# Middle norms moved to GpSimd, the last two sequences scaled singly, q copied in pairs, five more warming matmuls, new orders on all engines

## The chip, the cores and the metric

The kernel runs on one Trainium2 chip, the same program on all 8 of its cores, each on its own eighth of the 64 sequences. There is no traffic between cores. The metric is the device time in microseconds (us) of the slowest core. Engine names in profile rows: PE is TensorE's matmul, PEld its weight load, DVE is VectorE, ACT is ScalarE, POOL is GpSimd, SP is SyncE.

## The reference, cut to what matters

The input x is (64, 128, 256): 64 sequences of 128 tokens. The computation is one block:

- xn = layernorm(x); q = xn, k = v = ctx. An mLSTM cell with 8 heads of 32: gates from [q, k, v] (input gate and log-sigmoid of the forget gate, cumulative sum along the sequence), a decay matrix D = exp(log_D - rowmax), C = (q k^T / sqrt(32)) * D, a normaliser max(|row sum|, exp(-rowmax)), h = C v / normaliser, then a layernorm of h with a learned scale, added to x.
- A feed-forward part on layernorm(x): activations quantised per token to 8 bits, weights to -1, 0, 1; hidden = 256 -> 1024; a depthwise convolution of three taps along the tokens; silu; per-token quantisation again; 1024 -> 256; added to x.

The "middle norm" of this text is the layernorm between the two parts: (mid - mean) * rstd for each token.

## The kernel before

Each core has 8 sequences, i = 0 to 7, with tokens on the 128 partitions. There are no loops over hardware tiles in the usual sense: every engine has its own straight list of calls, written out by hand, and each call waits on semaphores for what it reads. An engine runs its list strictly in order, so a call that waits holds everything behind it.

Head. SyncE loads x and ctx in two groups of four sequences, then the weights. GpSimd builds the identity matrices in `first_constants` (L1080 to L1087), and raises `idents`; it then clears half of `q_heads` with one memset (`clear_heads`, L1098). TensorE runs `keep_warm(WARM)`, 14 matmuls of 128x128 on the identity, whose results nobody reads (each is two records in the profile, L357); they wait for `idents`. Then come the gate weights (`turn_gate_weights`) and the transposes `turn_qk(u)` of ctx (u = 0, 1, 4, 5) and of the normed x (u = 2, 3, 6, 7; two sequences each), which ScalarE copies to SBUF (`copy_qk`), and the gate matmuls `gate(u)`. ScalarE's `spread_heads(i)` copies q of one sequence into a block layout by four activations of 32x256 (L800).

Cell, for each sequence i and half c of the heads: `exponents` (TensorE), `decays` (ScalarE exp, L851), `score` (TensorE), `weigh` (VectorE, product of score and decay, L1322), `values` (TensorE), and on VectorE `row_sum`, `normaliser`, `inverse`, `cell_rows`, `cell_stats`, `cell_moments`, `weigh_cell`. The end of the cell, `finish_cell`, is GpSimd's for i = 0 to 4 and VectorE's for i = 5 to 7.

Middle. VectorE takes the statistics (`mid_stats`, `mid_moments(p)` for a pair p of sequences). GpSimd's `rstd_mid(p)` makes rstd with a small add (L1110) and a pow (L1111), and per sequence an offset `off3` = -mean*rstd (L1144, 128x1). ScalarE's `norm_mid(i)` (L856, 128x256) writes xn = mid*rstd + off3. VectorE's `max_mid(p)` waits for both norms of a pair; then come `scale_mid`, ScalarE's `quantise_mid`, VectorE's `dequantise_mid`, ScalarE's `high`, GpSimd's `low`, TensorE's `turn_ffn_in` and ScalarE's `copy_xt`.

Weights meanwhile: `sum_weights`, `round_weights` (ScalarE, 1 to 2 us each), `cut_weights` (VectorE, L1263, 128x2048), `turn_weights` and `copy_weights`.

Feed-forward, in three batches q of sequences 0-3, 4-5 and 6-7, eight chunks c each: `hidden(q, c)` on TensorE, `middle_tap` and `right_part` on ScalarE, `left_tap` and `right_tap` on VectorE (L1430, L1437), `add_right` on GpSimd, `turn_hidden`, `silu`, VectorE's `token_max` (L1444, over two sequences, 128x1024) and `token_scale`, GpSimd's `quantise` (L1165), `turn_back`, `round_back`, `ffn_out` and VectorE's `finish` (L1468). SyncE stores the result.

## Time and profile before

| what | value |
|---|---|
| time, median of 3 runs | 112.4 us (112.22 to 113.39) |
| profiled execution, its own time | 113.05 us |
| span of its slowest core (core 5) | 111.3 us |
| spans of the other cores | 108.0, 108.8, 110.3, 109.0, 109.2, 109.2, 109.3 us (cores 0 to 4, 6, 7) |
| mean granted TensorE clock | 0.985 on cores 2 and 5, 0.999 or 1.0 on the others |
| busy share of the span on core 5 | PE 88%, ACT 85%, DVE 79%, POOL 47% |

The span runs from the first to the last instruction of a core; the profiled execution's time has 1.75 us around it. A busy share is an average over stages with different limits, so it has to be read by stretches. A busy PE is not PE at its peak, since matmuls are pipelined.

### The profile page before, as it was taken

The page shows a single profiled execution, that of the slowest core. Times are in us where ns is not written, and L with a number is a line of the kernel's source. Part 1 is how long each engine was busy: PE and PEld are TensorE (multiplying, and loading weights), DVE is VectorE, ACT ScalarE, POOL GpSimd, SP SyncE. Part 2 cuts the span into 40 slices and gives each one's busy share as a digit, 9 for nine tenths or more (in the row PEclk, how much of TensorE's full clock was granted, in tenths as well). Part 3 has the DMA queues.
Part 4 walks back from the last instruction along what each step waited for, and adds up shares of the span by engine and source line. Part 5 has one row for each costly group of instructions (what it writes and reads, how often), then busy time and mean ns, then how long its engine had stood idle before and what let it go on. Part 6 is the DMA issues. An engine that isn't in the chain of part 4 may idle for free.

```text
span 111.3 us, 2147 instructions; the slowest of 8 cores (108.0 to 111.3 us)
## 1 busy us (share of the span) xinstructions
PE 98.2 (88%) x693; PEld 70.8 (64%) x693; DVE 87.6 (79%) x242; ACT 94.7 (85%) x185; POOL 52.6 (47%) x97
## 2 busy tenths in 40 slices
PE   0993999999999999999999798878998799988890
PEld 0982878685568759476758383336775677776770
DVE  1606742974898989978989999999999999999241
ACT  0771689997979999999999999999999999996650
POOL 7905254000002784888675820848226825770700
PEclk9998599999999999999999999999999999999999
DMA  2879998100000000000000000000000000002222
GB/s 22 187 174 303 346 323 218 12 1 3 1 3 6 3 2 6 0 3 0 0 0 0 0 9 0 0 0 0 0 6 0 0 0 3 0 6 94 94 92 96
DMA packets 7186, 5.60 MB, mean 50 GB/s; under 512 B 2680, under 2 KB 6904, under 8 KB 7176
## 3 DMA queue, kind: packets, MB, share of 16 engines
q1 hardware_dynamic: 7072, 5.43, 17.3%
q10 hardware_dynamic: 104, 0.05, 0.5%
q8 instruction: 5, 0.08, 0.3%
q14 instruction: 5, 0.04, 0.1%
HBM read 4.39 MB, written 1.05 MB: 49 GB/s over the span
## 4 chain that ended last, share of the span: by engine, by line
ACT 38%; PE 34%; issue 9%; DMA 8%; DVE 6%; POOL 2%; SPq 0%; ACTq 0%
DMA ctx_rows<-in_ctx 8%; ACT q_heads L800 6%; ACT hid L884 5%; ACT decay L851 5%; PE bank L588 4%; ACT tok L901 4%; PE hidden L534 4%; PE bank L409 4%; PE hidden L409 4%; PE bank L571 3%; ACT xn L856 3%; ACT xn L862 2%; PE bank L395 2%; ACT w1t L844 2%; PE score L395 2%
## 5 line engine op out<-in xcount | busy, mean ns | idle before, releaser
L486 PE MATMUL score<-q_heads,qk 128*128 128x512 f32 x32 | 16.7, 614 | 0.0
L500 PEld LDWEIGHTS bank<-vals,cmat 128*128 128x128 f32 x128 | 15.3, 192 | 0.8 <-issue 0.2
L500 PE MATMUL bank<-vals,cmat 128*128 128x33 f32 x128 | 15.1, 273 | 0.0
L1110 POOL TENSOR_SCALAR ve<-mv 128x1 f32<-128x1 f32 (+2 forms) x14 | 3.3, 235 | 24.5 <-DVE mv L1366 19.9
L534 PE MATMUL hidden<-xt,w1t 128*128 128x256 f16 (+1 forms) x64 | 12.0, 312 | 1.7 <-DVE hid L1437 0.9
L800 ACT ACTIVATE q_heads<-qk 32x256 f32<-32x256 f32 x32 | 13.1, 411 | 0.3
L1322 DVE SCALAR_TENSOR_TENSOR cmat<-score,decay 128x512 f32<-128x512 f32 x16 | 10.8, 680 | 2.4 <-ACT decay L851 2.0
L1165 POOL TENSOR_SCALAR tok<-tok,q 128x1024 f32<-128x1024 f32 x8 | 8.9, 1122 | 6.5 <-DVE q L1455 6.5
L884 ACT ACTIVATE hid<-hidden,conv_bias,tap 128x256 f32<-128x256 f32 (+1 forms) x16 | 11.1, 715 | 0.2 <-PE hidden L534 0.2
L910 ACT ACTIVATE hq<-bank 128x512 f16<-128x512 f16 x16 | 9.5, 654 | 2.0 <-PE bank L571 1.9
L1111 POOL TENSOR_TENSOR rs<-ve,half_neg 128x1 f32<-128x1 f32 (+2 forms) x14 | 10.0, 712 | 1.2
L1160 POOL TENSOR_TENSOR hid<-hid,right 128x254 f32<-128x254 f32 (+1 forms) x9 | 7.2, 798 | 6.2 <-DVE hid L1430 6.2
L534 PEld LDWEIGHTS hidden<-xt,w1t 128*128 128x128 f16 x64 | 5.7, 98 | 6.8 <-issue 3.2
L1444 DVE TENSOR_REDUCE mx<-tok 128x2 f32<-128x1024 f32 x8 | 9.7, 1210 | 0.0
L1430 DVE SCALAR_TENSOR_TENSOR hid<-hidden,tap,hid 128x254 f32<-128x254 f32 (+1 forms) x16 | 9.0, 573 | 0.2 <-ACT right L892 0.2
L1150 POOL TENSOR_TENSOR halves<-xn,halves 128x256 f16<-128x256 f32 x8 | 5.3, 671 | 7.7 <-ACT halves L867 7.7
L357 PE MATMUL bank<-ident_f 128*128 128x128 f32 x28 | 5.2, 371 | 2.9 <-POOL ident_h L1086 2.9
L357 PEld LDWEIGHTS bank<-ident_f 128*128 128x128 f32 x28 | 5.0, 283 | 2.9 <-POOL ident_h L1086 2.9
L588 PE MATMUL bank<-w2t,hq 128*128 128x256 f16 x48 | 6.2, 273 | 0.3 <-ACT hq L910 0.2
L534 PE MATMUL score<-xt,w1t 128*128 128x256 f16 (+1 forms) x32 | 5.7, 299 | 1.0 <-DVE hid L1437 0.6
L486 PEld LDWEIGHTS score<-q_heads,qk 128*128 128x128 f32 x32 | 5.3, 191 | 1.6 <-issue 1.0
L571 PE MATMUL bank<-ident_h,tok 128*128 128x128 f16 x64 | 5.6, 218 | 0.6 <-ACT hq L910 0.6
(154 smaller groups left out, 257.9 us busy)
## 6 DMA issues: line engine op xcount, KB each, us to landing
x_in<-in_x SPq DMA_DIRECT2D x2, 512.0 KB, 9.1
ctx_rows<-in_ctx SPq DMA_DIRECT2D x2, 512.0 KB, 10.5
hid<-in_w SPq DMA_DIRECT2D x1, 1024.0 KB, 13.3
hid<-in_w SPq DMA_DIRECT2D x2, 512.0 KB, 10.8
out<-mid SPq DMA_DIRECT2D x2, 256.0 KB, 2.1
out<-mid SPq DMA_DIRECT2D x4, 128.0 KB, 1.7
keys<-parts SPq DMA_DIRECT2D x18, 2.0 KB
ln_row<-in_ln_scale SPq DMA_DIRECT2D x1, 128.0 KB, 7.5
```

What stands on the lines that cost most here:

```text
L357: pe.matmul(to, ident_f[:], ident_f[:], start=True, stop=True)
L486: pe.matmul(b_score[:, c, :], qk[:, i, KC + c, :], q_heads[:, i % RING, c].rearrange("p r s -> p (r s)"), start=True, stop=True).then_inc( ...
L500: mm = pe.matmul(b_cell[:, CELL * h:CELL * (h + 1)], cmat[:, i % 2, h // HALF, h % HALF, :], vals[:, i, h, :], start=True, stop=True)
L534: mm = pe.matmul(chunk_bank(q, c), w1t[:, k % KC, c * P:(c + 1) * P], xt[:, g, k, at], start=k == 0, stop=k == 2 * KC - 1)
L588: mm = pe.matmul(out_bank[n], hq[:, c, i * S:(i + 1) * S], w2t[:, c, :], start=c == 0 and not second, stop=c == HC - 1 and not first)
L800: ins = act.activation(q_heads[rows, i % RING, :, r, :], qk[rows, i, 0:KC, :], ACT.Copy)
L884: act.activation(chunk(q, c), chunk_bank(q, c), ACT.Identity, bias=conv_bias[:, c:c + 1], scale=tap[:, c, 1:2]).then_inc(mid_tap, 1)
L910: act.activation(hq[:, half * HC // 2:(half + 1) * HC // 2, i * S:(i + 1) * S], back_bank[half][:].bitcast(F16)[:, 0:4 * P].rearrange("p ( ...
L1111: return pool.tensor_tensor(rs[:, lo:lo + n], ve[:, lo:lo + n], half_neg[:, 0:n], ALU.pow)
L1322: dve.scalar_tensor_tensor(out=cmat[:, i % 2, c], in0=b_score[:, c, :].rearrange("p (r s) -> p r s", r=HALF), scalar=DH ** -0.5, in1=decay ...
L1430: dve.scalar_tensor_tensor(out=t[:, :, 1:], in0=h[:, :, :S - 1], scalar=tap[:, c, 0:1], in1=t[:, :, 1:], op0=ALU.mult, op1=ALU.add).then_i ...
L1444: dve.tensor_reduce(mx4[:, g, at:at + 2, half], tok[:, at:at + 2, half * HID // 2:(half + 1) * HID // 2], AX.X, ALU.max, apply_absolute_va ...
```

## The change

- `norm_mid` and `off3` go. GpSimd's `rstd_mid(p)` now makes the norm itself, one tensor_scalar of 128x256 per sequence with two per-partition scalars, (mid - mean) * rstd, instead of the 128x1 offset.
- `spread_heads(i, n)` copies n sequences at once: single for i = 0 and 1, pairs for 2-3, 4-5 and 6-7.
- `token_max` and `token_scale` go by the list `SCALED`: pairs for 0 to 5, single for 6 and 7.
- `WARM` goes from 14 to 19.
- All four compute engines have a new order. On GpSimd the memset `clear_heads` comes ahead of `first_constants`, and `copy_vals` ahead of `rstd_x`. On TensorE `turn_qk(4)` and `turn_qk(5)` come ahead of `gate(2)`. On ScalarE `sum_weights(0)` goes behind the first `decays` and `log_sigmoid(1)` and `floor_of(0)` ahead of them.
- In the new VectorE order there stand, between `mid_moments(p)` and `max_mid(p)`: for p = 0, inverse(2), cell_rows(2), weigh(3,1), cut_weights(0), cell_stats(2), cell_moments(2), weigh(4,0); for p = 1, cell_rows(4), cell_stats(4), weigh(5,1), cell_moments(4), weigh(6,0), weigh_cell(4); for p = 2, weigh(7,1), left_tap(0,0), right_tap(0,0), row_sum(7); for p = 3, left_tap(0,7), right_tap(0,6), right_tap(0,7), left_tap(1,0).

```diff
@@ constants @@
-    WARM = 14
+    WARM = 19
...
-        off3 = sb("off3", [P, B], F32)
...
-        rstd3 = sem("rstd3")
...
-        MAXIMA = [(i // 2, half) for seqs in FFN for half in range(2) for i in seqs[::2]]
+        SCALED = ((0, 1), (2, 3), (4, 5), (6,), (7,))
+        SCALE_OF = {n: k for k, seqs in enumerate(SCALED) for n in seqs}
+        MAXIMA = [(k, half) for seqs in FFN for half in range(2) for k in range(len(SCALED)) if SCALED[k][0] in seqs]
...
@@ TensorE order @@
             turn_qk(2)
             turn_qk(3)
+            turn_qk(4)
+            turn_qk(5)
             gate(2)
             gate(3)
-            turn_qk(4)
-            turn_qk(5)
             score(0, 0)
-            score(0, 1)
+            gate(4)
             turn_qk(6)
-            gate(4)
             turn_qk(7)
             gate(5)
             gate(6)
+            gate(7)
             exponents(0, 0)
+            turn_floor(0)
             exponents(0, 1)
-            gate(7)
+            score(0, 1)
             exponents(1, 0)
-            turn_floor(0)
-            score(1, 0)
             exponents(1, 1)
             values(0)
+            score(1, 0)
             score(1, 1)
             exponents(2, 0)
-            score(2, 0)
             exponents(2, 1)
             values(1)
...
             turn_back(3, 1)
+            turn_back(4, 0)
             turn_hidden(6, 1)
             turn_hidden(7, 1)
+            turn_back(4, 1)
             ffn_out(2)
-            turn_back(4, 0)
             ffn_out(3)
-            turn_back(4, 1)
             turn_back(5, 0)
             turn_back(5, 1)
-            ffn_out(4)
             turn_back(6, 0)
             turn_back(6, 1)
+            ffn_out(4)
+            turn_back(7, 0)
             ffn_out(5)
-            turn_back(7, 0)
             turn_back(7, 1)
             ffn_out(6)
...
@@ ScalarE @@
-            def spread_heads(i):
+            def spread_heads(i, n):
 
                 act.wait_ge(qk_ready, UNIT.index((False, i // 2)) + 1)
                 if i == 0:
                     act.wait_ge(zeroed, 2)
                 if i >= RING:
-                    act.wait_ge(scores, 2 * (i - RING) + 2)
+                    act.wait_ge(scores, 2 * (i + n - 1 - RING) + 2)
+                at = i % RING
                 for r in range(HALF):
                     rows = slice(DH * r, DH * (r + 1))
-                    ins = act.activation(q_heads[rows, i % RING, :, r, :], qk[rows, i, 0:KC, :], ACT.Copy)
-                ins.then_inc(q_ready, 1)
+                    ins = act.activation(q_heads[rows, at:at + n, :, r, :], qk[rows, i:i + n, 0:KC, :], ACT.Copy)
+                ins.then_inc(q_ready, n)
...
-            def norm_mid(i):
-
-                act.wait_ge(rstd3, i // 2 + 1)
-                act.activation(xn[:, i, :], mid[:, i, :], ACT.Identity, bias=off3[:, i:i + 1],
-                               scale=rs3[:, i:i + 1]).then_inc(normed3, 1)
-
...
-            spread_heads(0)
+            spread_heads(0, 1)
+            copy_qk(4)
             log_sigmoid(0)
-            copy_qk(4)
             copy_qk(5)
-            spread_heads(1)
             copy_qk(6)
-            sum_weights(0)
             copy_qk(7)
+            spread_heads(1, 1)
+            floor_of(0)
+            log_sigmoid(1)
             decays(0, 0)
             decays(0, 1)
-            floor_of(0)
-            log_sigmoid(1)
+            sum_weights(0)
             decays(1, 0)
-            spread_heads(2)
+            decays(1, 1)
+            spread_heads(2, 2)
             sum_weights(1)
-            floor_of(1)
-            decays(1, 1)
+            sum_weights(2)
             decays(2, 0)
-            spread_heads(3)
             decays(2, 1)
-            sum_weights(2)
-            spread_heads(4)
+            spread_heads(4, 2)
             decays(3, 0)
+            decays(3, 1)
             round_weights(0)
-            decays(3, 1)
-            spread_heads(5)
-            spread_heads(6)
+            round_weights(1)
             decays(4, 0)
             copy_weights(0, 0)
+            copy_weights(0, 1)
             decays(4, 1)
-            round_weights(1)
-            spread_heads(7)
+            spread_heads(6, 2)
+            floor_of(1)
             decays(5, 0)
-            decays(5, 1)
-            copy_weights(0, 1)
-            norm_mid(0)
...
@@ GpSimd @@
                 for i in (2 * p, 2 * p + 1):
-                    ins = pool.tensor_scalar(off3[:, i:i + 1], mv3[:, i, 0:1], rs3[:, i:i + 1], -1.0, ALU.mult, ALU.mult)
-                ins.then_inc(rstd3, 1)
+                    pool.tensor_scalar(xn[:, i, :], mid[:, i, :], mv3[:, i, 0:1], rs3[:, i:i + 1], ALU.subtract,
+                                       ALU.mult).then_inc(normed3, 1)
...
+            clear_heads()
             first_constants()
-            clear_heads()
             more_constants()
             gate_weights()
+            copy_vals(0)
             rstd_x(0)
+            copy_vals(1)
             rstd_x(1)
-            copy_vals(0)
             finish_cell(0)
-            copy_vals(1)
             finish_cell(1)
+            rstd_mid(0)
             finish_cell(2)
             finish_cell(3)
-            rstd_mid(0)
+            low(0)
             rstd_mid(1)
+            low(1)
             finish_cell(4)
-            low(0)
-            rstd_cell(5)
-            low(1)
             low(2)
             low(3)
+            rstd_cell(5)
+            rstd_cell(6)
             rstd_mid(2)
-            rstd_cell(6)
-            low(4)
             add_right(0, 1)
             rstd_cell(7)
+            low(4)
+            low(5)
             add_right(0, 3)
...
@@ VectorE @@
-            def token_max(p, half):
-
-                g, at = p // 2, p % 2 * 2
-                dve.wait_ge(silu_done, TURNS.index((2 * p + 1, half)) + 1)
-                dve.tensor_reduce(mx4[:, g, at:at + 2, half],
-                                  tok[:, at:at + 2, half * HID // 2:(half + 1) * HID // 2], AX.X, ALU.max,
+            def token_max(k, half):
+
+                first, n = SCALED[k][0], len(SCALED[k])
+                g, at = first // SEQS, first % SEQS
+                dve.wait_ge(silu_done, TURNS.index((SCALED[k][-1], half)) + 1)
+                dve.tensor_reduce(mx4[:, g, at:at + n, half],
+                                  tok[:, at:at + n, half * HID // 2:(half + 1) * HID // 2], AX.X, ALU.max,
                                   apply_absolute_value=True).then_inc(absmax, 1)
 
-            def token_scale(p):
-
-                pair = slice(2 * p, 2 * p + 2)
-                at = p % 2 * 2
-                dve.wait_ge(absmax, MAXIMA.index((p, 1)) + 1)
-                step(dve.tensor_reduce(top4[:, pair], mx4[:, p // 2, at:at + 2, :], AX.X, ALU.max))
+            def token_scale(k):
+
+                first, n = SCALED[k][0], len(SCALED[k])
+                g, at = first // SEQS, first % SEQS
+                pair = slice(first, first + n)
+                dve.wait_ge(absmax, MAXIMA.index((k, 1)) + 1)
...
+            make_selectors()
             clear()
-            make_selectors()
             stats_x(0)
             norm_x(0)
             norm_x(1)
...
             norm_x(3)
             stats_x(1)
             norm_x(4)
+            norm_x(5)
             gate_min(0)
-            norm_x(5)
+            norm_x(6)
+            norm_x(7)
             gate_sums(0)
-            norm_x(6)
             gate_max(0)
-            norm_x(7)
             gate_parts(0)
             floor_logs(0)
             spread_parts(0, 0)
             spread_parts(0, 1)
+            gate_min(1)
+            gate_sums(1)
             weigh(0, 0)
+            gate_max(1)
+            floor_rows(0)
             weigh(0, 1)
-            gate_min(1)
-            floor_rows(0)
-            gate_sums(1)
-            gate_max(1)
-            weigh(1, 0)
             gate_parts(1)
             row_sum(0)
-            floor_logs(1)
             normaliser(0)
+            spread_parts(1, 0)
...
             token_max(3, 0)
+            token_max(4, 0)
             token_max(3, 1)
+            token_max(4, 1)
             token_scale(3)
+            token_scale(4)
```

## Rows read from the trace of the kernel before

**Rows 1.** Windows of core 5: stretch, length, busy us by engine (instructions), clock, DMA.

```profile
26.40:66.10 39.70, 39.07 (x253) 26.77 (x254) 36.22 (x109) 38.05 (x78) 22.41 (x44) 1.00 0.01 2
66.10:99.50 33.40, 29.69 (x231) 20.04 (x231) 32.83 (x81) 33.07 (x69) 18.43 (x25) 1.00 0.01 1
...
103.00:111.30 8.30, 5.18 (x52) 4.12 (x52) 2.51 (x6) 3.42 (x7) 1.87 (x2) 1.00 0.27 95
```

**Rows 2.** Timeline of core 0: start us, length us, engine, line, operation, tiles, count.

```profile
2.95 5.20 PE L357 MATMUL bank<-ident_f 128*128 128x128 f32 x28 [2.95 <-POOL ident_h L1086]
...
11.73 0.66 PE L395 MATMUL bank<-ident_f,xn 128*128 128x128 f32 x4
...
105.40 0.48 DVE L1468 SCALAR_TENSOR_TENSOR mid<-hidden,out,mid 128x256 f32<-128x256 f32 x1 [0.54 <-PE hidden L588]
```

**Rows 3.** The same of core 2, and its window from 60 to 70 us.

```profile
2.95 6.25 PE L357 MATMUL bank<-ident_f 128*128 128x128 f32 x28 [2.95 <-POOL ident_h L1086]
...
12.78 0.66 PE L395 MATMUL bank<-ident_f,xn 128*128 128x128 f32 x4
...
107.70 0.48 DVE L1468 SCALAR_TENSOR_TENSOR mid<-hidden,out,mid 128x256 f32<-128x256 f32 x1 [0.54 <-PE hidden L588]
...
60.00:70.00 10.00, 9.83 (x50) 5.33 (x50) 8.34 (x25) 8.69 (x15) 3.95 (x9) 0.83 0.00 1
```

**Rows 4.** The same timeline rows of core 5, the slowest.

```profile
2.94 5.23 PE L357 MATMUL bank<-ident_f 128*128 128x128 f32 x28 [2.94 <-POOL ident_h L1086]
...
10.71 1.97 PE L395 MATMUL score<-ident_f,ctx_rows 128*128 128x128 f32 x8 [0.18 <-DMA ctx_rows<-in_ctx]
...
15.00 0.66 PE L395 MATMUL bank<-ident_f,xn 128*128 128x128 f32 x4
...
108.65 0.48 DVE L1468 SCALAR_TENSOR_TENSOR mid<-hidden,out,mid 128x256 f32<-128x256 f32 x1 [0.54 <-PE hidden L588]
```

**Rows 5.** VectorE's waits from 26.4 to 66.1: waiter, releaser, us, times, longest.

```profile
DVE cmat L1322 <- ACT decay L851: 2.0, 1, 2.0
DVE rowabs L1334 <- PE bank L500: 1.0, 3, 0.5
```

**Rows 6.** Groups by line and shape: busy us, mean ns, idle before.

```profile
L1098 POOL MEMSET q_heads<- 128x2048 f32 x1 | 1.8, 1804 | 0.0
...
L1276 DVE TENSOR_TENSOR_SCAN csum<-zmin,softp 32x128 f32<-32x128 f32 x2 | 0.8, 408 | 0.0
...
L856 ACT ACTIVATE xn<-mid,off,rs 128x256 f32<-128x256 f32 x8 | 4.7, 603 | 0.2
...
L800 ACT ACTIVATE q_heads<-qk 32x256 f32<-32x256 f32 x32 | 13.1, 411 | 0.3
...
L1165 POOL TENSOR_SCALAR tok<-tok,q 128x1024 f32<-128x1024 f32 x8 | 8.9, 1122 | 6.5 <-DVE q L1455 6.5
```

**Rows 7.** The same groups: what the norms, their cover and the split maxima cost.

```profile
L1248 DVE TENSOR_SCALAR xn<-x_in,mv,rs 128x256 f32<-128x256 f32 x8 | 3.0, 409 | 2.9 <-POOL rs L1111 2.9
...
L1111 POOL TENSOR_TENSOR rs<-ve,half_neg 128x2 f32<-128x2 f32 x4 | 2.8, 711 | 0.3
...
L1322 DVE SCALAR_TENSOR_TENSOR cmat<-score,decay 128x512 f32<-128x512 f32 x16 | 10.8, 680 | 2.4 <-ACT decay L851 2.0 <-issue 0.4
...
L1430 DVE SCALAR_TENSOR_TENSOR hid<-hidden,tap,hid 128x508 f32<-128x508 f32 x6 | 4.3, 737 | 0.2 <-ACT right L892 0.2
...
L1444 DVE TENSOR_REDUCE mx<-tok 128x2 f32<-128x1024 f32 x8 | 9.7, 1210 | 0.0
...
L1403 DVE TENSOR_REDUCE mx<-xn 128x2 f32<-128x512 f32 x4 | 2.7, 676 | 0.3 <-ACT xn L856 0.3
```

**Rows 8.** Line 1144 by itself (ns min/median/max), and the timeline of core 5 near 52 us.

```profile
L1144 POOL TENSOR_SCALAR off<-mv,rs x8: 264/265/1234, 50.5 to 77.4; 128x1 f32<-128x1 f32 x8
...
52.16 1.47 POOL L1144 TENSOR_SCALAR off<-mv,rs 128x1 f32<-128x1 f32 x2
...
52.25 1.26 DVE L1263 TENSOR_SCALAR hid<-hid 128x2048 f32<-128x2048 f32 x1
```

More of the change, by code:

```diff
@@ L1505, in _ @@
             cell_stats(0)
+            cell_moments(0)
             spread_parts(1, 1)
-            cell_moments(0)
-            weigh(2, 0)
+            floor_logs(1)
             row_sum(1)
@@ L1512, in _ @@
             inverse(1)
+            weigh(2, 0)
             cell_rows(1)
-            weigh(2, 1)
-            weight_factors()
             cell_stats(1)
             cell_moments(1)
+            weigh_cell(1)
+            weigh(2, 1)
             mid_stats(0)
+            weight_factors()
+            weigh(3, 0)
+            mid_stats(1)
             row_sum(2)
             normaliser(2)
-            weigh_cell(1)
+            mid_moments(0)
             inverse(2)
-            weigh(3, 0)
             cell_rows(2)
-            cell_stats(2)
             weigh(3, 1)
             cut_weights(0)
+            cell_stats(2)
             cell_moments(2)
+            weigh(4, 0)
+            max_mid(0)
+            row_sum(3)
             weigh_cell(2)
-            row_sum(3)
             normaliser(3)
@@ L1535, in _ @@
             cell_moments(3)
-            weigh(4, 0)
             weigh_cell(3)
+            scale_mid(0, 0)
             weigh(4, 1)
-            mid_stats(1)
+            cut_weights(1)
+            scale_mid(0, 1)
+            row_sum(4)
+            weigh(5, 0)
             mid_stats(2)
-            row_sum(4)
             floor_rows(1)
-            mid_moments(0)
+            dequantise_mid(0)
             normaliser(4)
+            dequantise_mid(1)
+            mid_stats(3)
             inverse(4)
-            mid_stats(3)
+            mid_moments(1)
             cell_rows(4)
-            mid_moments(1)
             cell_stats(4)
-            weigh(5, 0)
             weigh(5, 1)
-            cut_weights(1)
-            max_mid(0)
             cell_moments(4)
-            scale_mid(0, 0)
+            weigh(6, 0)
+            weigh_cell(4)
+            max_mid(1)
             row_sum(5)
-            scale_mid(0, 1)
             normaliser(5)
-            weigh_cell(4)
+            scale_mid(1, 0)
             inverse(5)
+            scale_mid(1, 1)
             cell_rows(5)
-            weigh(6, 0)
-            dequantise_mid(0)
-            cell_stats(5)
-            dequantise_mid(1)
-            cell_moments(5)
-            max_mid(1)
-            scale_mid(1, 0)
-            weigh_cell(5)
-            scale_mid(1, 1)
-            mid_stats(4)
             weigh(6, 1)
@@ L1574, in _ @@
             dequantise_mid(3)
+            cell_stats(5)
+            mid_stats(4)
+            row_sum(6)
+            normaliser(6)
+            inverse(6)
+            cell_moments(5)
+            cell_rows(6)
+            weigh_cell(5)
+            cell_stats(6)
+            weigh(7, 0)
+            cell_moments(6)
             finish_cell(5)
@@ L1577, in _ @@
             mid_moments(2)
[L1578 to L1584 removed]
+            weigh(7, 1)
+            left_tap(0, 0)
+            right_tap(0, 0)
+            row_sum(7)
+            max_mid(2)
+            normaliser(7)
             weigh_cell(6)
[L1586 to L1587 removed]
+            scale_mid(2, 0)
+            inverse(7)
+            scale_mid(2, 1)
             finish_cell(6)
[L1589 to L1597 removed]
             cell_rows(7)
             left_tap(0, 1)
+            dequantise_mid(4)
+            left_tap(0, 2)
             cell_stats(7)
[L1601 removed]
+            right_tap(0, 2)
             cell_moments(7)
[L1603 removed]
+            dequantise_mid(5)
+            mid_stats(6)
             left_tap(0, 3)
+            left_tap(0, 4)
             weigh_cell(7)
[L1606 removed]
             right_tap(0, 4)
             finish_cell(7)
[L1609 removed]
+            left_tap(0, 5)
             mid_stats(7)
[L1611 removed]
+            left_tap(0, 6)
             mid_moments(3)
[L1613 removed]
             left_tap(0, 7)
@@ L1653, in _ @@
             left_tap(2, 6)
+            finish(0)
             left_tap(2, 7)
```

166 lines of the change are left out of this document (68 added, 98 removed).

## The prediction

> **What bounds the kernel now.** I read the windows of the slowest core first. From 26.4 to 66.1 us ScalarE is busy for 38.05 of 39.70 us and VectorE for 36.22; from 66.1 to 99.5 us ScalarE for 33.07 and VectorE for 32.83 of 33.40 [rows 1]. So ScalarE is full everywhere, but VectorE is nearly as full in the first stretch, with 3.48 us of idle time, and equally full in the second, with 0.57. Whatever is taken off ScalarE can be cashed only up to VectorE's idle time. That is the first thing to see: a change that empties ScalarE meets a second wall at once.
>
> Then I compared the cores, by one mark at the head and one at the end: the first transpose of the normed x (`turn_qk(2)`, call its start T) and the last `finish`. On core 0 they lie at 11.73 and 105.40 us, 93.67 apart [rows 2]; on core 5 at 15.00 and 108.65, 93.65 apart [rows 4]; the same difference, within 0.06, on all cores but core 2. From T on the program is rigid: a core that starts later by one microsecond ends later by one. Core 5 is slowest because its T is late, by 3.27 us against core 0. Its warming matmuls ended at 8.17, ctx arrived late, and the eight records of the first transposes took 1.97 us at 10.71 [rows 4]. Core 2 has a normal T of 12.78 but takes 94.92 us from there [rows 3], 1.27 more, with a granted clock of 0.83 between 60 and 70 us [rows 3]. The time is therefore T of the worst core, plus 93.65, plus 2.65 to the end of the span (111.3 less 108.65), plus the 1.75 us that lie around the span in the profiled execution (113.05). With T = 15.00 this gives 113.05. The median of the runs shown is 112.4, that is 0.65 lower: an execution in which the worst core had a little more luck.
>
> **The head: what the change costs.** GpSimd's memset of 1.80 us [rows 6] now precedes the identities, which `keep_warm` waits for. In the kernel before it stood behind them, beside other work. So warming starts at 2.95 + 1.80 = 4.75 us on every core. Fourteen warming matmuls took 5.20 us on core 0 and 6.25 on core 2 [rows 2, 3]; at core 2's rate a record takes 0.223 us, and core 5's slow records took 0.246 [rows 4]. The clock has two levels, 1.2 and 2.4 GHz, so I take half of the last, 0.12 us, for a record at the full rate (bounds: 0.12 and 0.223). Five more matmuls are ten records, 1.2 us, since by then the early slow ones are behind (1.2 to 2.2). From the end of warming to T it was 3.58 us on core 0 (8.15 to 11.73) and 3.58 on core 2 (9.20 to 12.78) [rows 2, 3]; TensorE works in order, so the gate transposes and `turn_qk(0)` stand behind the warming. T becomes 4.75 + 5.20 + 1.2 + 3.58 = 14.7 us on a core like core 0 and 15.8 on one like core 2. Three cores before had a long warming, so one of eight is likely to: the worst T is 15.8, against 15.00, which costs 0.8 us (bounds -0.3, if all are like core 0, and +1.8, if ten records take 2.2). The typical core loses 3 us, but it was not the one that counted; late data is now covered, since warming ends at 11 us or later. The later rstd_x behind `copy_vals` is covered by the same delay.
>
> **The first decays.** VectorE waited 2.0 us once for `decays(0,0)` [rows 5]. Now `gate_min(1)` and `gate_sums(1)` stand in that gap: three instructions on 32x128, the longest 0.41 us [rows 6], so up to 1.2 us. `log_sigmoid(1)` and `floor_of(0)` come ahead of `decays(0,0)` on ScalarE, but `sum_weights(0)`, the longest of the three, leaves it. I take a gain of 1.2 us (bounds 0 and 2.0).
>
> **The relief of ScalarE.** Eight norms of 0.603 us go, 4.8 us as durations, somewhat less as they overlap. Thirty-two q copies of 0.411 us become eight of 0.411 and twelve twice as long; each costs between 0.411 and 0.82, so this saves 0 to 4.9 us [rows 6], 2.4 by the middle of the two. Together some 6.5 us. None of it can be cashed beyond VectorE's idle time, 3.48 us from 26.4 to 66.1 [rows 1]. Part of that is waits for TensorE (1.0 on `values`, [rows 5]) and gaps between dependent instructions of one chain, which stay. There is also a new wait: both `round_weights` stand ahead of `decays(4,0)`. I take 1.4 us (bounds 0 and 2.6). From 66.1 to 99.5 VectorE has 0.57 us idle [rows 1]; I take nothing.
>
> **GpSimd.** The norm of 128x256 is not in the trace. Line 1144, the same operation on one column, takes 0.265 us and the 1024-column tensor_scalar 1.122 [rows 6, 8]; a straight line between them gives 0.265 + 255 x 0.84 ns = 0.48 us (bounds 0.41, VectorE's time for the same norm, and 1.23, the longest of line 1144). A pair then costs 0.43 us more on GpSimd than its two offsets did, and the pow of 0.711 ahead of it stays [rows 7]. The result is hidden by what VectorE has between `mid_moments(p)` and `max_mid(p)`. The tightest is p = 2: weigh at 0.680 and two taps at 0.737 [rows 7], 2.15 us, against 0.71 + 2 x 0.48 = 1.67 and the small add. Hence nothing; if a norm takes longer, that cover is gone, and `max_mid`, `scale_mid`, and the taps behind them on VectorE are late.
>
> The Trainium skill's "GPSIMD Engine Reference" (Engine selection) speaks against the move: elementwise work belongs on VectorE, GpSimd being about half as fast with two inputs, though near line rate with one. The rows give 0.48 against VectorE's 0.409 [rows 7], near line rate; at half of VectorE's speed a norm would be an estimated 0.82 us, the pair 0.7 longer, and the sum some 0.4 us higher at p = 2.
>
> **The tail.** Four maxima of 512 columns (0.676) replace two of 1024 (1.210): 2.70 against 2.42, 0.28 us longer [rows 7]. The scale of sequence 6 still stands behind all four, so its GpSimd quantisation starts no earlier. `turn_back(6)` now runs ahead of `ffn_out(4)`, which saves TensorE some idle time among its last 5.18 busy us of 8.30 [rows 1]. I take 0 (bounds -0.5 and +0.8).
>
> **Sum.** 113.05 + 0.8 - 1.2 - 1.4 = 111.25 us, 1.0% under the median.
>
> **Rivals.** (A) is the sum: VectorE becomes the wall, the head takes back part. For it speaks VectorE's 36.22 of 39.70. Its own range is 110.4 to 112.0, by halves of the bounds. Chance 0.47.
>
> (B) The new order keeps VectorE fed: the whole 3.48 us go. That is 2.1 more than in A: 109.15. For it speaks that ScalarE gains 6.5 us of slack; against it the dependent chains and the waits for TensorE. Chance 0.20.
>
> (D) No change: as in A, but a core with a late T has the loss that core 2 had, 1.27 us between 60 and 70: 112.5. For it speaks that now all cores have a late T, so any dip hits one; against it that one core of eight had it. Chance 0.20.
>
> (C) Slower: GpSimd's norms collide with VectorE. Two offsets took 1.47 us when `cut_weights` ran beside them, 52.16 to 53.6 against 52.25 to 53.5, one of them 1.234 [rows 8]. If each norm takes 1.23, a pair needs 0.71 + 2.46 us and the small add (at line 1144's 0.265 at most), 3.4 in all. At p = 2 `max_mid` then waits 3.4 - 2.15 = 1.2 us; at p = 1 (two weighs and four smaller operations) and p = 3 (three taps and a shorter one) I estimate 2.7 us of cover, so 0.7 each. That is 2.6 us: 113.85. It decides from about 1.2 us a norm. Against it: the longest collision stands beside a 1.26 us instruction, and such ones run only twice. Chance 0.13. The same page (Specifications) says that GpSimd shares its SBUF interface with VectorE, in contention with two-port modes and two-input instructions; the one collision in the trace agrees.
>
> **Chances and range.** About 1% is what a measurement here can tell from no change: under 111.28 is faster, over 113.52 slower. A lies a little more than half under the first bound (0.25) and the rest within; B is faster, D the same, C slower. Faster 0.45, same 0.42, slower 0.13. The range holds A, B and D, and leaves out C and a little below B: 109.1 to 113.0. It so takes in the bounds of the head and of VectorE's idle time one at a time.
>
> **What would show it.** Head: line 357 starting near 4.75 us, 38 records, ending at 11 to 12, and T at 14.7 to 15.8 on all cores, with their spans closer together. First decays: the 2.0 us wait of line 1322 gone. Relief: ScalarE's busy time lower by some 6 us, VectorE's idle time before the first tap lower by 1 to 2, and from there on VectorE as full as before. GpSimd: the norm at about 0.5 us and no wait of `max_mid` (line 1403 before). The prediction falls if T stays near 13 us, if VectorE's idle time does not shrink, or if `max_mid` waits for GpSimd.

## The result and the profile after

The changed kernel takes 118.25 us (median of 4 runs, 117.98 to 118.43) against 112.4 (112.22 to 113.39): 1.0524 times as long, interval 1.0477 to 1.0571. The prediction was 111.25 us, with a range of 109.1 to 113.0; it was wrong in sign and 7.0 us short. The profiled execution took 118.3 us; the spans of its cores lie between 114.3 and 116.5. In e3 and e11 below, single cores were disturbed in all executions but one; the time of that one is given (the medians are 121.46 and 115.97 us).

The timeline of core 2, the slowest, answers to [rows 2 to 4] (start us, length us, engine, line, operation, tiles, count):

```profile
4.69 6.89 PE L357 MATMUL bank<-ident_f 128*128 128x128 f32 x38 [4.69 <-POOL ident_h L1070]
...
15.16 0.66 PE L395 MATMUL bank<-ident_f,xn 128*128 128x128 f32 x4
...
113.56 0.48 DVE L1454 SCALAR_TENSOR_TENSOR mid<-hidden,out,mid 128x256 f32<-128x256 f32 x1 [0.39 <-PE hidden L588]
```

The head went as forecast: warming starts at 4.69 us and T, the first transpose of the normed x, is 15.16 here and 14.2 to 15.7 on the eight cores. But from T to the last `finish` it is now 98.4 us (113.56 less 15.16), and 97.0 to 98.6 on the others, where it was 93.65 [rows 2, 4]. Most of the loss lies behind T.

The windows of core 5 answer to [rows 1] (stretch, length, busy us of PE, PEld, DVE, ACT and POOL with counts, granted clock, DMA):

```profile
26.40:66.10 39.70, 38.93 (x237) 25.95 (x235) 34.32 (x105) 33.30 (x59) 24.38 (x37) 0.96 0.01 2
66.10:99.50 33.40, 28.10 (x203) 18.38 (x203) 30.14 (x72) 29.53 (x59) 20.78 (x25) 0.95 0.00 1
```

ScalarE is relieved: in the first stretch 6.4 us idle (39.70 less 33.30), where it had 1.65. But VectorE has 5.38 us idle, where it had 3.48, and in the second stretch 3.26 in place of 0.57. The stages are no longer limited by either engine's work; both wait. VectorE's waits on core 2 say for whom (waiter, releaser, us in all, times, longest):

```profile
DVE mx L1387 <- POOL xn L1128: 5.0, 4, 1.5
...
DVE hid L1414 <- ACT hid L879: 1.5, 2, 1.1
```

The wait of 2.0 for the first decay [rows 5] is gone. It was filled rather than shortened: the first `weigh` of core 2 starts 11.54 us behind T (at 26.70 us), where it was 11.47 (at 24.25). And `max_mid` waits for GpSimd's norm each of the four times. The page of core 2 has the chain of work that ended last, by engine and then by line, and the norm's price, beside the q copies, now mostly paired:

```profile
PE 40%; DVE 33%; POOL 18%; issue 5%; ACT 2%; POOLq 0%; ACTq 0%
POOL xn L1128 9%; DVE hid L1414 7%; PE bank L357 6%; DVE mx L1429 6%; PE score L486 5%; PE bank L500 4%; DVE hid L1421 4%; PE bank L409 3%; PE hidden L409 3%; PE bank L588 3%; POOL rs L1095 3%; DVE mx L1387 2%; PE bank L395 2%; DVE cmat L1306 2%; DVE xn L1403 2%
...
L1128 POOL TENSOR_SCALAR xn<-mid,mv,rs 128x256 f32<-128x256 f32 x8 | 10.7, 1341 | 0.4
L801 ACT ACTIVATE q_heads<-qk 32x512 f32<-32x512 f32 (+1 forms) x20 | 10.8, 539 | 0.2
```

I had put a norm at 0.48 us. It takes 1.341 in the mean and is the largest item of the chain. The timeline of core 2 around the first and the third pair shows the price twice, with a clash and without:

```profile
42.15 1.22 DVE L1247 TENSOR_SCALAR hid<-hid 128x2048 f32<-128x2048 f32 x1
...
42.28 3.40 POOL L1128 TENSOR_SCALAR xn<-mid,mv,rs 128x256 f32<-128x256 f32 x2
...
45.71 0.69 DVE L1387 TENSOR_REDUCE mx<-xn 128x2 f32<-128x512 f32 x1 [1.18 <-POOL xn L1128]
...
66.92 2.44 POOL L1128 TENSOR_SCALAR xn<-mid,mv,rs 128x256 f32<-128x256 f32 x2
...
69.39 0.69 DVE L1387 TENSOR_REDUCE mx<-xn 128x2 f32<-128x512 f32 x1 [1.10 <-POOL xn L1128]
```

A pair takes 2.44 us, 1.22 a norm, with nothing long beside it; only the pair beside `cut_weights` takes 0.96 more, all of it in one norm of 2.18 us. That one clash agrees with the Trainium skill, "SBUF — State Buffer" (Who interferes with whom): an instruction of VectorE in a two-port mode, which a tensor_scalar can enter, and one of GpSimd exclude each other for a whole instruction.

TensorE then starves, and its clock falls. Windows of core 2 (columns as above):

```profile
68.00:70.00 2.00, 2.00 (x10) 0.78 (x8) 0.90 (x4) 1.52 (x3) 1.35 (x2) 1.00 0.00 0
70.00:72.00 2.00, 0.13 (x1) 0.00 (x0) 2.00 (x9) 1.14 (x3) 0.00 (x0) 1.00 0.02 4
72.00:74.00 2.00, 1.04 (x4) 0.31 (x4) 2.00 (x5) 2.00 (x5) 1.09 (x1) 1.00 0.00 0
74.00:76.00 2.00, 1.75 (x5) 0.68 (x6) 2.00 (x7) 0.76 (x3) 1.39 (x3) 0.64 0.00 0
76.00:78.00 2.00, 2.00 (x9) 1.03 (x8) 1.94 (x5) 1.54 (x3) 0.96 (x1) 0.50 0.00 0
```

VectorE is idle for 1.10 of the 2.00 us from 68 to 70, which is its wait for the third pair. Behind it come 0.69 of maxima and small work, and the tap for which the next `hidden` waits starts only at 71.47. So TensorE has 0.13 us of work from 70 to 72 and 1.04 from 72 to 74; then the granted clock is 0.64 and 0.50; the latter is the lower of its two levels (1.2 of 2.4 GHz). Core 2 has a second such dip at 50 to 54 us, behind 1.23 us of TensorE's work from 48 to 50. Seven of the eight cores have a mean clock of 0.966 to 0.971, where in the profiled execution before only cores 2 and 5 lay under 0.99, at 0.985.

### The profile page after: what moved, and what is told of

It reads as the page before. It is cut to its first block, busy times and chain, and to the rows that moved or that the text cites. A ratio compares the mean times of both kernels' runs of the same rounds, so it can differ in the third digit from the quotient of the medians.

```text
span 116.5 us, 2151 instructions; the slowest of 8 cores (114.3 to 116.5 us)
## 1 busy us (share of the span) xinstructions
PE 100.2 (86%) x703; PEld 72.3 (62%) x703; DVE 87.4 (75%) x248; ACT 89.2 (77%) x165; POOL 61.3 (53%) x97
## 4 chain that ended last, share of the span: by engine, by line
PE 40%; DVE 33%; POOL 18%; issue 5%; ACT 2%; POOLq 0%; ACTq 0%
POOL xn L1128 9%; DVE hid L1414 7%; PE bank L357 6%; DVE mx L1429 6%; PE score L486 5%; PE bank L500 4%; DVE hid L1421 4%; PE bank L409 3%; PE hidden L409 3%; PE bank L588 3%; POOL rs L1095 3%; DVE mx L1387 2%; PE bank L395 2%; DVE cmat L1306 2%; DVE xn L1403 2%
## 5 line engine op out<-in xcount | busy, mean ns | idle before, releaser
L486 PE MATMUL score<-q_heads,qk 128*128 128x512 f32 x32 | 17.2, 637 | 0.0
L500 PE MATMUL bank<-vals,cmat 128*128 128x33 f32 x128 | 15.3, 273 | 1.0 <-DVE cmat L1306 0.8
L879 ACT ACTIVATE hid<-hidden,conv_bias,tap 128x256 f32<-128x256 f32 (+1 forms) x16 | 10.4, 649 | 2.1 <-PE hidden L534 2.0
L1128 POOL TENSOR_SCALAR xn<-mid,mv,rs 128x256 f32<-128x256 f32 x8 | 10.7, 1341 | 0.4
L801 ACT ACTIVATE q_heads<-qk 32x512 f32<-32x512 f32 (+1 forms) x20 | 10.8, 539 | 0.2
L357 PE MATMUL bank<-ident_f 128*128 128x128 f32 x38 | 6.9, 366 | 4.7 <-POOL ident_h L1070 4.7
L1306 DVE SCALAR_TENSOR_TENSOR cmat<-score,decay 128x512 f32<-128x512 f32 x16 | 10.8, 675 | 0.1
L905 ACT ACTIVATE hq<-bank 128x512 f16<-128x512 f16 x16 | 9.0, 604 | 1.8 <-PE bank L571 1.8
L1095 POOL TENSOR_TENSOR rs<-ve,half_neg 128x1 f32<-128x1 f32 (+2 forms) x14 | 9.3, 667 | 1.2
L1429 DVE TENSOR_REDUCE mx<-tok 128x2 f32<-128x1024 f32 (+1 forms) x10 | 9.7, 993 | 0.0
L357 PEld LDWEIGHTS bank<-ident_f 128*128 128x128 f32 x38 | 6.7, 278 | 4.7 <-POOL ident_h L1070 4.7
L857 ACT ACTIVATE xn<-xn,q 128x256 f32<-128x256 f32 x8 | 4.0, 506 | 3.9 <-DVE q L1398 3.9
## 6 DMA issues: line engine op xcount, KB each, us to landing
hid<-in_w SPq DMA_DIRECT2D x2, 512.0 KB, 11.7
```

What stands on the lines that cost most here:

```text
L357: pe.matmul(to, ident_f[:], ident_f[:], start=True, stop=True)
L486: pe.matmul(b_score[:, c, :], qk[:, i, KC + c, :], q_heads[:, i % RING, c].rearrange("p r s -> p (r s)"), start=True, stop=True).then_inc( ...
L500: mm = pe.matmul(b_cell[:, CELL * h:CELL * (h + 1)], cmat[:, i % 2, h // HALF, h % HALF, :], vals[:, i, h, :], start=True, stop=True)
L801: ins = act.activation(q_heads[rows, at:at + n, :, r, :], qk[rows, i:i + n, 0:KC, :], ACT.Copy)
L879: act.activation(chunk(q, c), chunk_bank(q, c), ACT.Identity, bias=conv_bias[:, c:c + 1], scale=tap[:, c, 1:2]).then_inc(mid_tap, 1)
L905: act.activation(hq[:, half * HC // 2:(half + 1) * HC // 2, i * S:(i + 1) * S], back_bank[half][:].bitcast(F16)[:, 0:4 * P].rearrange("p ( ...
```

## The experiments

T is as in the prediction; "behind T" is from T to the last `finish` on cores at full clock (0.999 or 1.0), or on all cores where none was, both in the profiled execution. Times are medians; e11 and e3 have one execution each. Each ratio is to the kernel before as measured beside that run (112.1 to 112.5 us).

| run | T, us | behind T, us | time, us | ratio to before |
|---|---|---|---|---|
| before | 11.7 to 15.0 | 93.65 | 112.4 | 1 |
| changed kernel | 14.2 to 15.7 | 97.0 to 98.6 (dips) | 118.25 | 1.0524 |
| e2 before, norms on GpSimd | 11.5 to 13.7 | 96.9 | 116.57 | 1.0338 |
| e6 the same, fast form | 11.5 to 12.9 | 94.4 to 94.7 | 112.39 | 1.0013 |
| e12 before, no norm (another result) | 11.7 to 13.0 | 92.95 | 110.83 | 0.9853 |
| e7 before, q in pairs | 11.3 to 13.2 | 93.1 | 110.83 | 0.9892 |
| e13 e7 and split scale | 12.0 to 13.0 | 93.3 | 110.80 | 0.9881 |
| e8 e6 and e7 | 11.6 to 13.6 | 94.2 to 94.5 | 112.49 | 1.0037 |
| e4 before, new head | 14.2 to 15.6 | 93.65 | 113.88 | 1.0134 |
| e10 before, 19 warming matmuls | 12.7 to 14.0 | 93.65 | 112.21 | 1.0009 |
| e5 changed, fast form | 14.3 to 15.3 | 93.3 | 114.44 | 1.023 |
| e14 e5, memset moved back | 12.4 to 13.8 | 93.3 to 93.7 | 112.86 | 1.0062 |
| e9 e5, whole old head | 11.3 to 13.2 | 94.1 to 95.0 | 113.75 | 1.0123 |
| e11 e7 and first decays | 11.6 to 13.4 | 94.2 | 112.35 | |
| e3 changed, norms on ScalarE | 14.4 to 15.6 | 96.7 to 98.8 (dips) | 117.69 | |

**What a norm costs on GpSimd.** My theory: the price of the form written there is the loss. Rivals: the clash with VectorE, or the new orders. The first run has one form of the norm for each pair of sequences, in the changed kernel.

```diff
-  xn = pool.tensor_scalar(mid, mean, rs, subtract, mult)        # all pairs
+  pair 0: tensor_scalar(mid, mean, rs, subtract, mult)
+  pair 1: off = mean*rs*-1;  tensor_scalar(mid, rs, off, mult, add)
+  pair 2: tensor_scalar(mid, mean, subtract);  tensor_scalar(xn, rs, mult)
+  pair 3: tensor_tensor(mid, mean, subtract);  tensor_tensor(xn, rs, mult)
```

> The changed kernel with four forms of the same norm on GpSimd, one per pair, the result being the same: pair 0 as changed, one tensor_scalar (subtract, multiply) with two per-partition scalars; pair 1 one tensor_scalar (multiply, add) with two per-partition scalars, after an offset of 128x1; pair 2 two tensor_scalars with one per-partition scalar each (subtract, then multiply); pair 3 two tensor_tensor operations with the scalars broadcast. In the changed kernel pair forms took 1.21 to 1.22 us undisturbed. If the second scalar pointer is what costs, pair 1 takes about 1.2 us too and the two halves of pair 2 some 0.4 to 0.5 each. If the subtraction is what costs, pair 1 takes about 0.5 and in pair 2 only the subtraction is long (1.1 or so). If every tensor_scalar of 256 columns on GpSimd costs about 1.1, whatever its form, all of them are near 1.1. Pair 3 should take 0.61 each, as the product with a broadcast scalar did in the kernel before.

The groups of its core 2 by line and shape (busy us, mean ns, idle before):

```profile
L1130 POOL TENSOR_SCALAR xn<-mid,mv,rs 128x256 f32<-128x256 f32 x2 | 3.4, 1701 | 0.1
...
L1138 POOL TENSOR_SCALAR xn<-mid,mv 128x256 f32<-128x256 f32 x2 | 1.9, 926 | 0.1
L1139 POOL TENSOR_SCALAR xn<-xn,rs 128x256 f32<-128x256 f32 x2 | 1.8, 924 | 0.2
...
L1141 POOL TENSOR_TENSOR xn<-mid,mv 128x256 f32<-128x256 f32 x2 | 1.2, 613 | 0.1
L1135 POOL TENSOR_SCALAR xn<-mid,rs,off 128x256 f32<-128x256 f32 x2 | 1.1, 554 | 0.2
```

The same 128x256 with two per-partition scalars takes 0.554 us as (mult, add) and 1.21 to 1.22 as (subtract, mult) with nothing long beside it; one operation alone takes 0.925, whichever of the two, and so whichever scalar, it is. So neither the two scalars nor a clash makes the price: the pair of operations does. None of the readings that I had put ahead of the run fits the 0.925; why one operation costs more than this pair stays open. (The run as a whole took 120.14 us; two single operations cost 1.85 us a norm, two tensor_tensor 1.23.)

Then the same form went into the whole changed kernel (e5), and both forms into the kernel before (e2, e6), whose orders were kept.

```diff
-  xn = pool.tensor_scalar(mid, mean, rs, subtract, mult)
+  off = pool.tensor_scalar(mean, rs, -1, mult, mult)            # 128x1
+  xn = pool.tensor_scalar(mid, rs, off, mult, add)
```

> The changed kernel with only the form of its norm on GpSimd changed: -mean*rstd in one small instruction per sequence, then (mult, add) with two pointers, which took 0.554 us where (subtract, mult) took 1.22. Price theory (the slow form is the main cause): a pair of sequences gets 2 x 0.67 - 2 x 0.1 (the small ones) = 1.1 us earlier to max_mid, four pairs, of which max_mid waited 1.18 to 1.47 each: up to 4.4 us back, 113.9 to 115, and the waits of max_mid for the norm fall from 5.0 to under 2. Orders theory (the new orders and the clock that they lower are the main cause, as the run with ScalarE norms at 117.7 hints): 116.5 to 118, whatever max_mid waits. My first forecast's assumption taken whole (the price of 0.48 alone was wrong): 111.3 to 112.5.

> The kernel before with the norms alone moved to GpSimd, every order kept. Theory (the norm itself is the cause): two norms take 2.44 us instead of two offsets of 0.5, so GpSimd hands over 1.9 us later per pair; max_mid waits at p = 0 and 2, and finish_cell(4) behind the second pair holds mid_stats(4): slower than before by 1 to 3 us, 113.5 to 115.5. Rival (the new orders are the cause, the norm harmless): no slower than before, 111 to 112.5, as ScalarE loses 4.8 us of work.

> The kernel before with its middle norms on GpSimd in the (mult, add) form, its orders kept. With the (subtract, mult) form it took 116.6. Price theory: 8 x 0.67 = 5.3 us of GpSimd time less, so 112.0 to 113.5, with the wait of TensorE for the split halves (2.3 and 3.9 there) shrunk below 1. If GpSimd is simply the wrong place whatever the price (it is queued behind finish_cell and low): 115 to 116.5. If ScalarE's relief (8 x 0.39 us) is worth its size as I forecast: below 111.5.

The form alone is worth 3.8 us in the changed kernel (118.25 to 114.44) and 4.2 in the kernel before (116.57 to 112.39). Spans and clocks of e5 by core, and what waits for its norm on core 1:

```profile
core 0: 111.9 us, clock 0.982
core 1: 110.4 us, clock 1.000
```

```profile
DVE mx L1391 <- POOL xn L1132: 2.4, 4, 1.0
```

Cores at full clock have spans of 110.2 to 110.9 us in e5 (one has 111.6), and 113.1 to 113.3 in those executions of the changed kernel that had such cores: about 2.7 us is the waiting itself. The rest is the clock. The slowest cores have two dips in the changed kernel and one in e5; one costs 1.2 us (behind T, e5 has 93.3 on cores at full clock and 94.5 on the others). My first forecast with the price alone mended, 111.3 to 112.5, was refuted: 114.44. Something else costs some 2 us. The new orders behind the head are not it: the same norm and the same paired q copies in the old orders (e8, below) need 94.2 to 94.5 us behind T, e5 with the new orders 93.3.

**The orders without the norms on GpSimd.** I put the norms of the changed kernel back on ScalarE, at places of my choice.

```diff
   decays(4, 0)
+  norm_mid(0)
+  norm_mid(1)
...
   copy_xt(3)
+  norm_mid(4)
+  norm_mid(5)
```

> The changed kernel with the norms back on ScalarE (behind decays(4,0), decays(6,0), copy_xt(3), and round middle_tap(1,0)) and the offsets back on GpSimd, all else as changed. Theory (the norm itself): the 5.0 us of max_mid's waits go, and with them the stretches of lower clock at 50 to 60 and 70 to 80 us: 111 to 113. Rival (the new orders): still 116 or more.

117.69 us, the number that the rival forecast. It tells little all the same, because it made waits of its own, on core 3:

```profile
POOL hid L1160 <- DVE hid L1430: 10.1, 3, 6.3
...
ACT xn L859 <- POOL off L1144: 4.4, 4, 2.8
PEld hidden L536 <- DVE hid L1430: 4.3, 2, 2.2
```

ScalarE stands 4.4 us in line for the offsets. An instruction put into an order made without it says little about that order.

**The head.** First the whole of it in the kernel before, then its warming matmuls alone.

```diff
-    WARM = 14
+    WARM = 19
...
+            clear_heads()
             first_constants()
-            clear_heads()
...
+            copy_vals(0)
             rstd_x(0)
-            rstd_x(1)
-            copy_vals(0)
+            copy_vals(1)
+            rstd_x(1)
             finish_cell(0)
-            copy_vals(1)
...
+            make_selectors()
             clear()
-            make_selectors()
```

> The kernel before with the head of the change alone: the memset of q_heads ahead of the identities, selectors ahead of the clear, copy_vals ahead of rstd_x, 19 warming matmuls. Theory: the first transpose of the normed x starts at 14.2 to 15.7 us on every core, as in the changed kernel, against 11.7 to 15.0; from there 93.65 us as before: 112.4 to 113.6, that is 0 to 1.1% over the kernel before. Rival (the head costs the typical core's 3 us in full): 115 or more. Rival (warm TensorE gives more back): under 112.

> The kernel before with 19 warming matmuls in place of 14 and nothing else; warming still starts at 2.95 us. With the whole head part T rose from 12.7 to 14.9 on the typical core and the time by 1.5 us. If the memset ahead of the identities (1.80 us) is what shifts T: here T rises by no more than 0.5 and the time is 112.2 to 112.9. If the ten more records are what shifts it (1.2 to 2.2 us of TensorE): T 13.8 to 15, 113.2 to 113.9.

113.88 us, ratio 1.0134 (1.0109 to 1.0159): the head alone costs 1.5 us. The five matmuls alone cost nothing in all, 112.21, ratio 1.0009 (0.9967 to 1.0052), although T of the worst core rises to 14.0. The timeline of core 6 of that run, the one with the latest T:

```profile
2.95 7.42 PE L357 MATMUL bank<-ident_f 128*128 128x128 f32 x38 [2.95 <-POOL ident_h L1086]
...
10.65 1.09 PE L395 MATMUL score<-ident_f,ctx_rows 128*128 128x128 f32 x8
...
13.95 0.66 PE L395 MATMUL bank<-ident_f,xn 128*128 128x128 f32 x4
```

Both prices are net of something else: the dips. Of 42 executions of the kernel before that were timed beside the experiments, 33 have a core with a mean clock of 0.985 or less, and in 27 it is the slowest core. None of the four executions of e4 has such a core, and only three of the ten of e10. So in these orders a later T is paid back in part by a missing dip of some 1.27 us [rows 3]; why it goes missing is not shown. Against the nine executions without a dip (111.1 to 112.0 us, median 111.5) the head costs 2.4 us, and the seven of e10 without one (median 112.1) give the five matmuls 0.6. One such dip stood in the head of the kernel before, on core 5:

```profile
8.00:10.00 2.00, 0.18 (x2) 0.00 (x0) 1.34 (x4) 0.00 (x0) 1.07 (x2) 1.00 1.04 280
...
11.00:12.00 1.00, 1.00 (x6) 1.00 (x5) 0.07 (x1) 0.14 (x1) 0.90 (x1) 0.50 1.02 327
```

TensorE had 0.18 us of work in 2 us, and then eight transposes took 1.97 us [rows 4] where core 6 above needs 1.09.

Then the memset alone went back behind the identities in e5 (e14), and the whole old head (e9).

> The changed kernel with the (mult, add) norm (114.44 us) and the memset moved back behind the identities; 19 warming matmuls and the rest of the new head kept. If the memset's place is the whole loss of the head (in the kernel before, 19 matmuls alone cost nothing): T 12.7 to 14.0, T to finish 93.3 to 94.5, 112.7 to 113.3. If the new orders need a late T whatever the cause: T to finish 95 and more on most cores, 113.7 to 114.5. If the late warming is needed against dips of the clock: more cores with a granted clock under 0.99 than four of eight.

> The changed kernel with the (mult, add) norm and with the head of the kernel before (14 warming matmuls, identities ahead of the memset, the old order of the first constants, selectors and copies). If head, norm form and new orders add up: from the first transpose of the normed x (T) to the last finish 93.3 us without a dip of the clock, as in the run with the new head, T back at 11.5 to 13.5, so 111.8 to 112.9. If the new orders need the late head (they put more TensorE work ahead of the first scores): T to finish 95 or more, 113.5 to 114.5. If ScalarE's relief of 2.6 us that I forecast was hidden by the head: T to finish about 91, 109.5 to 110.5.

e14: 112.86 us, so the memset's place is worth 1.6 us in that kernel, and behind T it is 93.3 to 93.7 against 93.3. e9, expected at 111.8 to 112.9 if the parts add up, took 113.75: with 14 matmuls and the old order of the copies and selectors the cores at full clock need 94.1 to 95.0 behind T. So the parts do not simply add; which of the edits that e9 undoes and e14 keeps does it was not separated.

**What ScalarE's relief is worth.** The paired q copies alone (e7), and the kernel before without its middle norm (e12: the maxima and the quantisation read the sum as it is, so the result is another), in both with the orders kept.

```diff
-  spread_heads(2)    # four activations of 32x256 each
-  spread_heads(3)
+  spread_heads(2, 2) # four activations of 32x512
```

> The kernel before with one part of the change alone: q copied for two sequences at once from sequence 2 on (three calls of four instructions in place of six), placed where the earlier of the two stood. ScalarE loses 8 x 0.411 - 8 x (0.62 - 0.411) = about 1.6 us of work. If ScalarE were the only wall: about 1.6 less, 110.8. If VectorE stands beside it: 111.2 to 112. If the later wait (for the scores of the sequence i + 1 - 4, not i - 4) stalls ScalarE: 112.5 to 114.

> The kernel before without its middle norm: ScalarE's eight norms of 0.603 us are left out (the maxima and the quantiser read the un-normed sum), all orders kept. It is the most that taking the norms off ScalarE can bring with these orders. By my capped relief (VectorE's idle time): T to finish 93.65 falling by 1.0 to 1.5, 110.9 to 111.4. If ScalarE was the only wall: by up to 4.8, 107.6 to 109. If TensorE or the chain through VectorE holds the pace anyway: by less than 0.5, 111.9 to 112.4.

Behind T the pairs give 0.5 us and the missing norm 0.7, of 2.3 and 4.8 us of work that leaves ScalarE (32 copies of 0.411 are 13.1 us, [rows 6]; now they are 10.8, 0.62 for a pair). So there is a cap, but the runs do not show it at VectorE, where I had read it. Core 2 of e7 in the window of [rows 1], one of ScalarE's waits in it, and the chain that ended last by engine, before (core 5) and in e7 (core 2):

```profile
26.40:66.10 39.70, 39.09 (x252) 26.48 (x251) 37.09 (x115) 36.60 (x67) 21.96 (x44) 1.00 0.01 2
...
ACT decay L852 <- PE hidden L476: 2.5, 2, 1.9
...
ACT 38%; PE 34%; issue 9%; DMA 8%; DVE 6%; POOL 2%; SPq 0%; ACTq 0%
...
PE 59%; ACT 28%; POOL 4%; issue 4%; DVE 3%; POOLq 0%; ACTq 0%
```

VectorE keeps 2.61 us of idle time and has 3% of the chain; TensorE has 0.61 us left and 59% (57% in e12), and ScalarE waits 2.5 us for it. So the wall behind ScalarE looks to be TensorE's chain; no run sped TensorE up to settle it. The time falls by more than 0.5 and 0.7, by 1.45 and 1.6 us, and that is the clock: no core lies under 0.99 in the six executions of e7 or in the profiled one of e12. The 110.8 us that e7's expectation gave for ScalarE as the only wall was so met by another cause. Putting both reliefs together with the norms on GpSimd in the fast form (e8) gives 112.49: the norm's 0.7 is not only lost, e6 needs 94.4 where e12 needs 92.95, so even at 0.55 us a norm the move to GpSimd gives back 1.45. It shows less at `max_mid` than at TensorE, which on core 4 waits 4.2 us for GpSimd's `low` in e6 and 2.6 in e12.

> The kernel before with the norms on GpSimd in the fast form and q copied in pairs, orders kept: the two reliefs of ScalarE together and none of the new orders. If the new orders are what costs: 111 to 112.5, at or below before. If the paired copies or the place of the norms cost as such: the sum of the two runs of the parts, 113 and above.

**The first decays and the tail.** Each on top of the paired copies. The decays first (on TensorE `gate(7)` and the first turn of the floor move ahead as well).

```diff
   # ScalarE
-  sum_weights(0)
   copy_qk(7)
+  floor_of(0)
+  log_sigmoid(1)
   decays(0, 0)
   decays(0, 1)
-  floor_of(0)
-  log_sigmoid(1)
+  sum_weights(0)
   # VectorE
+  gate_min(1)
+  gate_sums(1)
   weigh(0, 0)
...
```

> The kernel before with q copied in pairs (110.83 us) and, besides, the change's order of the first decays alone: gate(7) and the first turn of the floor ahead on TensorE, floor_of(0) and log_sigmoid(1) ahead of decays(0,0) and sum_weights(0) behind them on ScalarE, gate_min(1) and gate_sums(1) ahead of weigh(0,0) on VectorE. My step of -1.2 as forecast: the wait of 2.0 for the first decay gone and T to finish 93.1 falling to about 91.9: 109.4 to 110.0. If the wait is only filled with work that something later waits for anyway (TensorE's chain sets the pace, 59% of the chain in the paired run): 110.5 to 111.2. If the later decays come later for it: 111.3 to 112.5.

112.35 us, against 110.83; seven of eight cores need 94.2 behind T in place of 93.1. VectorE's waits of core 2 from 15 to 40 us:

```profile
DVE zmin L1267 <- ACT softp L809: 2.3, 2, 1.8
DVE cmat L1320 <- ACT decay L852: 1.6, 2, 1.3
```

The gate work that was to fill the gap is itself not ready: ScalarE waits 1.8 us for its matmul, VectorE 1.8 for ScalarE, and the decays now stand behind it; VectorE still waits 1.6 for them.

The tail's edit was four maxima of one sequence in place of two of a pair, a scale for each, and `turn_back(6)` ahead of `ffn_out(4)`.

> The kernel before with q copied in pairs (110.83 us) and the last part of the change alone: sequences 6 and 7 scaled one by one (four maxima of 512 columns in place of two of 1024) with TensorE's new order of the last turns (turn_back(6) ahead of ffn_out(4)). Forecast term of the tail 0, bounds -0.5 and +0.8 around 110.83: 110.3 to 111.6. If the 0.28 us of longer maxima count and the second scale (four small instructions on VectorE) stands ahead of the finishes: T to finish 93.1 becomes 93.6 to 94. If the quantisation of 6 starts earlier in effect: 92.6.

110.80 against 110.83 us: nothing, as forecast. This kernel (0.9881, 0.9861 to 0.9901) and e7 (0.9892, 0.986 to 0.9924) beat both given ones, by just over 1%.

## Why the prediction was wrong, step by step

- **T, and what a core needs behind it.** The reading held: 93.65 us in e4 and e10 too, with T 1 to 2 us later on most cores. But I built the time of the kernel before on core 5's late T and left core 2's dip of 1.27 us [rows 3] to rival D, as one core of eight. The dip is what the kernel before usually pays (27 of 42 executions): its median of 112.4 is a core with a dip, not one with a late T. In the traces of the kernel before and after, dips stand behind stretches in which TensorE had less to do (1.49 us of work from 58 to 60 us on core 2 before); the change gave most cores two.
- **The head, +0.8.** T came out right (14.7 to 15.8 forecast, 14.2 to 15.7 measured); its price is 1.5. The step that failed is "The typical core loses 3 us, but it was not the one that counted". Core 5's T of 15.00 belonged to one execution: in the profiled executions of eight runs with 14 matmuls and the identities first, the latest T was 12.9 to 13.7. A head that delays all cores costs the difference to those, 2.0 to 2.8 us (15.65 in e4), less the dip that e4 no longer has. The five matmuls, which I charged with 1.2, cost 0.6 among executions without a dip and nothing in all; the place of the memset costs 1.6 (e5 against e14).
- **The first decays, -1.2.** The wait vanished in the changed kernel, as forecast, but the first `weigh` came no earlier there, and the same order alone cost 1.1 us behind T. The words "up to 1.2 us" took the gap as free for work whose inputs I had not looked at. What this step did inside the changed kernel was not separated.
- **The relief, -1.4.** Near in size where each part stands alone (0.5 and 0.7 behind T), but for a reason that the runs do not bear out: the cap was read from VectorE's 36.22 us, and the same row of [rows 1] has TensorE at 39.07 of 39.70, which I passed over. Nor was it kept: with the fast form, the changed kernel has 93.3 behind T, 0.35 under before, not 2.6.
- **GpSimd, 0.** This step failed and decided the sign. The straight line went through two instructions of another form, (mult, mult) on one column and (mult, add) on 1024 [rows 6, 8]. For (mult, add) it was good (0.48 against 0.554), for the (subtract, mult) of the diff it was not (1.22). The cover was also too generous: at 0.554 `max_mid` still waits 2.4 us in all.
- **Rival C, chance 0.13,** had the price: 1.23 us a norm, 1.22 measured. Its reason, a collision, holds for one norm of eight. At p = 2 its wait was right too (1.2, measured 1.10 on core 2), but with 0.7 each at p = 1 and 3 (1.47 and 1.25) and nothing at p = 0 (1.18) its 2.6 us stand against 5.0. That the slow form costs 2.7 us more than the fast one at full clock is another difference, and near 2.6 by chance. It came out at 113.85 because it kept the reliefs of 2.6, had the waits too short and knew no second dip. I dismissed the price together with the reason. The bound of 1.23 was a reason to give it more than 0.13.
- **The rule beside the price.** I set the Trainium skill's "GPSIMD Engine Reference" (Engine selection), near line rate with one input, beside my 0.48. The trace bears it out for one form only: 0.554 us is 1.35 times VectorE's 0.409 for a norm of this size [rows 7], 1.22 is three times it.

Put together, by runs: 118.25 less 114.44 is 3.8 us for the form, 114.44 less 112.86 is 1.6 for the memset, and 112.86 less 112.4 is 0.5 (0.7 to the 112.13 measured beside it) for all the rest, a net of gains and losses that were not all separated.

## What to carry to other kernels

Price an instruction from a row with the same operations, not only the same engine and shape; where no such row exists, let the upper bound carry real chance, and ask which wait decides the sign if it holds. Before a relief is sized, look for the next full engine in every column of the row, TensorE's too. Work that moves to an idle engine enters its dependent chain with its full latency: here 0.55 us a norm, with GpSimd half idle, gave back twice what the busy engine had gained. And a stall that starves TensorE can be paid twice, once as the wait and once in the clock after it.

## What the runs showed of the hardware

- A tensor_scalar of 128x256 in fp32 on GpSimd takes 0.554 us as (mult, add), 0.925 as a subtract or a mult alone, and 1.21 to 1.22 as (subtract, mult); a tensor_tensor against a broadcast column takes 0.613. Two operations can cost less than one of them.
- The granted clock fell to its lower level behind stretches like 0.13 and 1.04 us of TensorE's work in 2 us each. A dip costs 1.2 us behind T (93.3 against 94.5 in e5). Where it went missing, 0.5 us less behind T (e7) was worth 1.45 in time, and a T 1 us later (e10) nothing.
